# A block-wise long convolution: the inverse transform and the gate of a unit are issued behind the next unit's forward transform

## The diff under test

On TensorE the inverse transform and the gate projection of unit n-1 move behind the transposes, the input projection and the forward transform of the same iteration. On ScalarE the SiLU of the gate moves to the end of the iteration, behind the copies of the spectrum. On VectorE the gate multiply comes behind the last product of a unit instead of behind the third at the latest. No operation is added or taken away.

```diff
                 for n in range(-2, UNITS + 1):
-                    if inside(n - 1):
-                        pe.wait_ge(z_made, 2 * n)
-                        if n - 1:
-                            pe.wait_ge(y_done, n - 1)
-                        for ct in range(CU):
-                            for mt in range(2):
-                                for c in range(2):
-                                    last = nc.tensor.matmul(p_i[:, ct, :], z_spec[:, mt, c, ct * P:(ct + 1) * P], inverse[:, mt, c, :],
-                                                            start=(mt + c == 0), stop=(mt + c == 2))
-                        last.then_inc(i_done, 1)
-                        if n - 1:
-                            pe.wait_ge(gate_done, n - 1)
-                        project(n - 1, CH, p_g).then_inc(g_done, 1)
                     if inside(n + 1):
                         pe.wait_ge(u_done, n + 2)
...
                             if q % 2:
                                 last.then_inc(f_done, 1)
                     if inside(n - 1):
+                        pe.wait_ge(z_made, 2 * n)
+                        if n - 1:
+                            pe.wait_ge(y_done, n - 1)
+                        for ct in range(CU):
+                            for mt in range(2):
+                                for c in range(2):
+                                    last = nc.tensor.matmul(p_i[:, ct, :], z_spec[:, mt, c, ct * P:(ct + 1) * P], inverse[:, mt, c, :],
+                                                            start=(mt + c == 0), stop=(mt + c == 2))
+                        last.then_inc(i_done, 1)
+                        if n - 1:
+                            pe.wait_ge(gate_done, n - 1)
+                        project(n - 1, CH, p_g).then_inc(g_done, 1)
+                    if inside(n - 1):
                         pe.wait_ge(y_done, n)
...
             def _(act):
...
-                    if inside(n - 1):
-                        act.wait_ge(g_done, n)
-                        if n - 1:
-                            act.wait_ge(o_done, n - 1)
-                        nc.scalar.activation(gate[:, :, :], p_g[:, :, :], ACT.Silu).then_inc(gate_done, 1)
...
                         for q in range(BANKS):
                             act.wait_ge(f_done, (n + 1) * BANKS + q + 1)
                             nc.scalar.activation(spec[:, slot, :, :, :].rearrange("p m f c -> p (m f) c")[:, 2 * q:2 * q + 2, :], p_f[q][:, :, :], ACT.Copy).then_inc(f_copied, 1)
+                    if inside(n - 1):
+                        act.wait_ge(g_done, n)
+                        if n - 1:
+                            act.wait_ge(o_done, n - 1)
+                        nc.scalar.activation(gate[:, :, :], p_g[:, :, :], ACT.Silu).then_inc(gate_done, 1)
...
-                            if inside(n - 1) and idx == min(2, count - 1):
+                            if inside(n - 1) and idx == count - 1:
                                 gated(n - 1)
```

## The computation

```python
xz = einsum('bld,ed->bel', hidden_states, W_in)
x, z = split(xz, 2, axis=1)
xc = conv_b + sum(conv_w[:, j] * xp[:, :, j:j + L] for j in range(4))   # xp: x padded in front
x = silu(xc)
y = irfft(rfft(x, n=2 * L) * rfft(k_ssm, n=2 * L))[..., :L]
y = (y + x * D_skip) * silu(z)
return einsum('bhl,dh->bld', y, W_out)
```

## Baseline

| what | value |
| --- | --- |
| time, median of 3 (lowest to highest) | 13537.1 us (13530.22 to 13540.6) |
| profiled execution: time, span | 13516.88 us, 13515.1 us |
| busy over the span: PE, VectorE, ScalarE | 44%, 74%, 62% |
| stretch 11204 to 11776 us (convolution): PE, VectorE, ScalarE busy | 484.38, 510.21, 159.84 us of 572 |
| granted TensorE clock in that stretch | 0.92 |
| from one `z_spec` to the next, blocks 0, 1, 2, 3, 4 of the second sequence | 9.8, 14.3, 17.9, 17.8, 21.0 us |

### Profiler output for the unedited kernel

One profiled execution on the slowest core, in us unless ns is written; L12 is line 12 of the kernel. 1 busy time (PEld: TensorE's weight loads), 2 busy tenths in 40 slices (PEclk: granted clock), 3 DMA queues, 4 the chain that ended last, 5 costly groups with the idle time before them and its releaser, 6 DMA issues. The chain is left out here.

```text
span 13515.1 us, 222513 instructions
## 1 busy us (share of the span) xinstructions
PE 5932.7 (44%) x53122; PEld 4394.7 (33%) x53138; DVE 10018.5 (74%) x54576; ACT 8441.8 (62%) x42771; POOL 202.8 (2%) x278
## 2 busy tenths in 40 slices
PE   7222222222222222222222222222267778788998
PEld 6222222222222222222222222222243446653335
DVE  3777777777777777777777777777746838857874
ACT  4666666666666666666666666666635622353665
POOL 0000000000000000000000000000000000011000
PEclk8555555555555555555555555555569978897999
DMA  1100010010001000100010000001000000001100
GB/s 47 20 14 14 15 19 14 14 20 14 14 14 20 14 14 14 20 14 14 14 20 14 14 17 17 14 14 20 14 11 3 2 20 5 7 29 43 29 25 20
DMA packets 339797, 227.46 MB, mean 17 GB/s; under 512 B 27666, under 2 KB 324571, under 8 KB 338272
## 3 DMA queue, kind: packets, MB, share of 16 engines
q1 hardware_dynamic: 338528, 213.76, 7.4%
HBM read 187.87 MB, written 25.43 MB: 16 GB/s over the span
## 5 line engine op out<-in xcount | busy, mean ns | idle before, releaser
L526 PE MATMUL scan_p_car<-scan_hs,scan_mean_mat 32*32 32x2 f32 x16392 | 577.8, 198 | 6838.2 <-DVE scan_hb L653 6825.6
L526 PEld LDWEIGHTS scan_p_car<-scan_hs,scan_mean_mat 32*32 32x32 f32 x16392 | 402.0, 135 | 7017.1 <-DVE scan_hb L653 7004.4
L571 ACT ACTIVATE scan_act_ps<-scan_act_ps 128x64 f32<-128x64 f32 (+1 forms) x8193 | 1642.2, 200 | 64.5
L571 ACT ACTIVATE scan_act_ps<-scan_r 128x64 f32<-128x64 f32 x2048 | 466.2, 228 | 1875.0 <-DVE scan_r L650 1875.0
L553 PE MATMUL scan_p_y<-scan_c_masked,scan_hb 128*64 128x4 f32 x16384 | 1234.2, 253 | 0.0
L531 PE MATMUL scan_p_car<-scan_eps_row,ones 1*128 1x3 f32 x4102 | 1198.3, 360 | 38.7 <-DMA scan_a_log<-L_attn_a_A_log 38.5
L571 ACT ACTIVATE scan_cm<-scan_dl,scan_s 128x64 f32<-128x64 f32 x2049 | 712.2, 348 | 729.0 <-DVE scan_s L676 729.0
L650 DVE TENSOR_TENSOR scan_c<-scan_V,scan_cm 128x64 f32<-128x64 f32 x4096 | 739.4, 222 | 468.8 <-ACT scan_cm L571 423.8
L553 PEld LDWEIGHTS scan_p_y<-scan_c_masked,scan_hb 128*64 128x64 f32 x16384 | 1055.4, 216 | 34.3
L531 PEld LDWEIGHTS scan_p_car<-scan_eps_row,ones 1*128 1x128 f32 x4102 | 1020.6, 308 | 71.4 <-DMA scan_a_log<-L_attn_a_A_log 38.9
L653 DVE SCALAR_TENSOR_TENSOR scan_uw<-scan_w,scan_rsq 128x64 f32<-128x64 f32 x2048 | 461.7, 225 | 659.7 <-ACT scan_rsq L571 654.2
(11 more groups left out here) (451 smaller groups left out, 17952.2 us busy)
## 6 DMA issues: line engine op xcount, KB each, us to landing
scan_step_in<-scan_scratch SPq DMA_DIRECT2D x520, 256.0 KB, 6.1
qk_scratch<-qkv_parts SPq DMA_DIRECT2D x32, 384.0 KB, 2.5
attn_qT<-qk_scratch SPq DMA_DIRECT2D x192, 64.0 KB, 2.2
attn_kT<-qk_scratch SPq DMA_DIRECT2D x192, 64.0 KB, 2.2
scan_scratch<-prep_dts SPq DMA_DIRECT2D x32, 256.0 KB, 2.1
x<-L_attn_a_x SPq DMA_DIRECT2D x1, 4096.0 KB
out<-x SPq DMA_DIRECT2D x1, 4096.0 KB
filter_taps<-c_kT SPq DMA_DIRECT2D x1, 2048.0 KB
```

The source lines that it names most:

```text
L526: last = nc.tensor.matmul(p_car[slot][rows, 0:2], mean_mat[rows, :], hs[rows, :], start=False, stop=True)
L571: nc.scalar.activation(dst, src, func, **kw).then_inc(counts[par]["act"], 1)
```

## Measured

The kernel now needs 0.59% more time.

The changed kernel takes 13614.51 us (median of 3, 13610.51 to 13615.77) against 13537.1: 1.0059 times as long, with an interval of 1.0039 to 1.0079. It is slower by 77 us. The profiled execution took 13614.51 us (span 13612.7).

The account below looks back on a forecast made before the run. VectorE was taken to bound the long convolution, with a new chain of 18.6 us per unit bounding the short units. Added intervals of 26 + 17 + 6 + 4.5 = 53 us on 13537.1 gave 13590 us, 13568 to 13630 at 8 in 10.

Parts of the forecast that it names:

- a loop through three engines: Long convolution, short units: filter, SiLU, transposes, transform, inverse, gate projection, multiply and stores become one chain, 18.6 us per unit.
- all become about 18.6: Blocks 0 to 3: intervals of 9.8, 14.3, 17.9 and 17.8 us change by +8.8, +4.3, +0.7 and +0.8.
- The sum: Convolution's extra time by block, 26 + 17 + 6 + 4.5 = 53 us, with blocks 4 to 7 unchanged.
- a risk upwards: TensorE pauses twice per unit; a lower granted clock afterwards would stretch transform and inverse by a microsecond or two per unit.
- the forecast's 53: Total predicted loss in us, from the longer intervals of blocks 0 to 3 and the first sequence's early second unit.
- 4.5 us more for the first sequence's second unit: Start of the first sequence: its early second unit was to cost some 4.5 us on top of the block intervals.
- keep 21.0 us: Blocks 4 to 7: intervals stay at 21.0 us, since the chain fits under it.
- Moving the multiply changes nothing for units of up to three lags: VectorE: placing the gate multiply behind the last product was to cost such units nothing.
- The cap on the gain: VectorE's idle time in blocks 0 to 2, for gate and output product, 20.2 + 25.0 = 45.2 us, limits any gain.
- the hoped-for gain: Strongest way to not slower: chain overlaps more, VectorE's 45.2 us idle goes, 13492 us; faster was given 0.04.

## Looking back

### Why the prediction was right in direction and a third too small

The kernel became slower by 0.59% (0.39 to 0.79), 13614.5 us, where 13590 with a range of 13568 to 13630 had been forecast.

**The main cause, as forecast: a loop through three engines.** Before the change the inverse of a unit ran as soon as its spectrum was there. After it, the inverse stands behind the next unit's transform, which needs VectorE's filter; the gate multiply needs the inverse; and the next filter comes behind the gate multiply in VectorE's program. So the chain of one short unit (a unit of blocks 0 to 3) no longer overlaps that of the next: 18.47 us from gate multiply to gate multiply at full clock, against 18.6 forecast. VectorE's wait for the gate grew from 20.2 to 111.0 us, and the stretch from the first spectrum store to the last from 562.1 to 638.4 us. With only the gate multiply moved in the kernel before, the stretch was 573.0 us, so the other 65.4 of the 76.3 us come with the orders on TensorE and ScalarE.

With the filter moved ahead of the gate multiply and the addition behind the first product, and everything else as changed, the kernel took 1.0026 times the time before instead of 1.0059, and the units of blocks 1 and 2 took 16.0 us (one 16.6). That cut took 42.7 of the 76.3 us, which hold a part of what the lower clock costs (below). The other 33.6, most of them in blocks 0 and 1, were left with the filter out of the loop. In the trace it is then TensorE's own program that goes round, busy for 14.52 us of a unit of 16.0 and waiting 1.48 us for a gate multiply that comes behind the next transform; that this makes up all of the 33.6 is not shown.

The Trainium skill ("PSUM — Partial Sum Buffer", section "Engine vs sequencer instructions") says that "ScalarE/VectorE/GpSimdE queues are strict FIFO". The trace of the changed kernel agrees: VectorE was idle for 8.28 us ahead of a gate multiply while the input of the next filter, which stands behind it, was ready.

**The step that failed: the short units "all become about 18.6".** Three of the fifteen did so (18.5 us), and eleven took 19.3 to 20.4. The sum had priced TensorE's lower granted clock at nothing, and only named it as a risk upwards. With TensorE's pauses filled by matmuls of no use, these fourteen units all took 18.5 us, the granted clock of the stretch rose from 0.90 to 0.97, and the stretch fell from 638.4 to 617.3 us. So the missing term is 21 us, nearly all of the 24 by which the forecast was short. The 55.2 us that were left with the pauses filled are close to the forecast's 53, and so are their parts: 25.5 in block 0 (26 forecast), 21.3 in block 1 (21.5) and 4.8 in blocks 2 and 3 (6). In block 1 the sum had 4.5 us more for the first sequence's second unit, without a row for them; its interval grew by 8.8 us, to 21.6, which is that and the 4.3 of the others.

**The long units "keep 21.0 us", because the chain fits under VectorE's work.** Nearly: they took 21.1 to 21.8, and the last one 21.3 instead of 18.6, 6.8 us in all, for which the sum had nothing. The last one's 2.6 us come from the gate multiply's move: with the multiply back in its old place that unit took 18.6 us again.

**"Moving the multiply changes nothing for units of up to three lags."** Nearly right for these: made alone in the kernel before, the move cost 2.7 us in block 0 and 0.3 in blocks 1 to 3. In the long units it cost 7.9 us, about what the changed kernel pays there. In all that is 10.9 us of the stretch; by the time of the whole kernel it can't be told from nothing (1.0008, 0.9999 to 1.0018). In the changed kernel the move saves time on the whole: with only the multiply put back it took 1.0140, since VectorE then waited for the gate in the middle of its products and the long units grew to 27-28 us.

**The cap on the gain: VectorE's waits for the gate and for the output product, 45.2 us.** The wait for the output product did fall, from 25.0 to 4.5 us. The other half of the hoped-for gain, the wait for the gate, turned into the loss, from 20.2 to 111.0 us.

### What to carry to other kernels

Before moving work behind other work on one engine, follow the moved result to its reader and on through that engine's program, until you are back at the work it was moved behind: if you get there, the units run one after the other and the sum of the chain is the new price of a unit. Such a price is only seen where the busiest engine has slack, so take it unit by unit. And where a chain leaves TensorE with pauses, price the chain at both levels of the clock.

### What the runs showed of the hardware

In the changed kernel the same two pauses of TensorE, 1.48 and 2.24 us, stood in units with both outcomes: one of 18.5 us ran at a granted clock of 1.00 throughout, one of 20.15 us at 0.91, with the input projection behind the second pause at 3.11 us instead of 1.89. Filling the pauses down to 0.19 and 0.52 us left all units of blocks 0 to 3 but the first sequence's start-up at 18.5 us. The Trainium skill ("TensorE: Matmul & The Clock Gate", section "HAM oscillation — how this bites in real kernels") describes a kernel whose matmuls fall back to half clock behind each wait. The runs agree in part, as here only some of the waits brought the lower level, 1.2 instead of 2.4 GHz; the eight matmuls of an output projection took 3.78 us at it, behind a wait of 4.35 us, and those of a projection at the full clock 1.89. Why one unit fell and the next with the same pauses did not, no run here shows.
